# Scan input products and combine products on GpSimd from DMA-spread rows, one tile of decays

### What does this kernel compute?

```python
xz = x @ W_in; x_in, z = split(xz)                  # 512 channels each
u = silu(causal_conv4(x_in) + conv_b)
dt_lr, Bm, Cm = split(u @ W_xproj)                  # 16, 16, 16 columns
delta = softplus(dt_lr @ W_dt + b_dt)
dA = exp(delta[..., None] * A)                      # decay, 16 states per channel
dBu = (delta * u)[..., None] * Bm[:, :, None, :]    # input product
h = dA_t * h + dBu_t                                # scan over 512 tokens
y_t = sum_n h * C_t
out = ((y + D_skip * u) * silu(z)) @ W_out

combine = route(x, gate)                            # top 4 of 16 experts, 0 elsewhere
down = silu(x @ expert_up) @ expert_down            # for each of 16 experts
moe_out = sum_e combine[:, e] * down[e]
shared = silu(x @ shared_up) @ shared_down
```

### What does the change do?

The products with rows of B (input) and with rows of `comb` (combine) move from VectorE to GpSimd. ScalarE copies the 16 rows of B, and later the 16 rows of `comb`, to SBUF and stores them in DRAM; the sync engine's queue loads each row back, spread over 128 partitions, into a ring of two tiles (`b_wide`, `comb_wide`). Those loads, and the loads of the next block's x, now stand in one program order on that queue. The scan state `hs` gets two buffers, the decays `dA` keep one tile per channel block instead of two. TensorE no longer spreads B and `comb`. The experts' matmuls and the router share one PSUM bank (`UP_BANK`); the convolution reads PSUM directly and is done in steps 7 to 10 of the round; the token projection's second half takes two steps, not four.

```diff
+B_SLOTS = 2
+COMB_SLOTS = 2
...
-    if -1 <= k < KSTEP - 1:
-        parts.append(("B", k + 1))
...
+    b_wide = sb("b_wide", [P, B_SLOTS, S])
+    dA = sb("dA", [P, 2, S])
+    comb_wide = sb("comb_wide", [P, COMB_SLOTS, S])
+    b_dram = nc.dram_tensor("b_dram", [NS, S], F32, kind="Internal").ap()
+    comb_dram = nc.dram_tensor("comb_dram", [E, S], F32, kind="Internal").ap()
...
-    dA = view(0, 2, 2, S)
-    hs = view(2048, 2, S)
-    hC = view(3072, 2, 2, S)
+    hs = view(0, 2, 2, S)
+    hC = view(2048, 2, 2, S)
...
-            for b in range(1, B):
-                load_x(b, 0)
-                load_x(b, 1)
+            def load_b(b, k):
+                if k >= B_SLOTS:
+                    sp.wait_ge(scan_pool.sem, scan_pool.at(b, f"dBu{k - B_SLOTS}"))
+                elif b:
+                    sp.wait_ge(scan_pool.sem, scan_pool.at(b - 1, f"dBu{k - B_SLOTS + KSTEP}"))
+                if k == 0:
+                    sp.wait_ge(b_stored, 16 * (b + 1))
+                n = k % NS
+                sp.dma_start(b_wide[:, k % B_SLOTS, :], b_dram[n:n + 1, :].to_broadcast([P, S])).then_inc(b_loaded[k % B_SLOTS], 16)
+            def load_comb(m, e):
+                j = SC + e
+                if e >= COMB_SLOTS:
+                    sp.wait_ge(expert_pool.sem, expert_pool.at(m, f"c{j - COMB_SLOTS}"))
+                elif m:
+                    sp.wait_ge(expert_pool.sem, expert_pool.at(m - 1, f"c{j - COMB_SLOTS + E}"))
+                if e == 0:
+                    sp.wait_ge(comb_stored, 16 * (m + 1))
+                sp.dma_start(comb_wide[:, e % COMB_SLOTS, :], comb_dram[e:e + 1, :].to_broadcast([P, S]))\
+                    .then_inc(comb_loaded[e % COMB_SLOTS], 16)
+            COMB_FROM = TURN_AT + B_SLOTS
+            for b in range(B):
+                for k in range(KSTEP):
+                    load_b(b, k)
+                    if b + 1 < B and k == B_SLOTS:
+                        load_x(b + 1, 0)
+                    if b + 1 < B and k == B_SLOTS + 3:
+                        load_x(b + 1, 1)
+                    if b and k >= COMB_FROM:
+                        load_comb(b - 1, k - COMB_FROM)
...
+            G = nc.gpsimd
+            def scan_input(b, k):
+                half = k // NS
+                if k <= 1:
+                    pool.wait_ge(entry_vector.sem, entry_vector.at(b, f"{'du0' if k == 0 else 'delta1'}"))
+                if k == NS:
+                    pool.wait_ge(entry_vector.sem, entry_vector.at(b, "du1"))
+                if k >= 2:
+                    pool.wait_ge(scan_vector.sem, scan_vector.at(b, f"hC{k - 2}"))
+                pool.wait_ge(b_loaded[k % B_SLOTS], 16 * ((KSTEP // B_SLOTS) * b + k // B_SLOTS + 1))
+                G.tensor_tensor(hs[:, k % 2], du[:, 2 * half:2 * half + 2, :], spread_over(b_wide[:, k % B_SLOTS, :], 2), ALU.mult)\
+                    .then_inc(scan_pool.sem, 1)
+            def weigh(m, j):
+                e = j - SC
+                pool.wait_ge(expert_vector.sem, expert_vector.at(m, f"a{j}"))
+                pool.wait_ge(comb_loaded[e % COMB_SLOTS], 16 * ((E // COMB_SLOTS) * m + e // COMB_SLOTS + 1))
+                G.tensor_tensor(m_act[:, j % 2, :], m_act[:, j % 2, :], comb_wide[:, e % COMB_SLOTS, :], ALU.mult)\
+                    .then_inc(expert_pool.sem, 1)
+            def rnd(b, before):
+                for k in range(KSTEP + 2):
+                    if k < KSTEP:
+                        scan_input(b, k)
+                    if before and SC <= k - 2 - MOE_AT < MOE:
+                        weigh(b - 1, k - 2 - MOE_AT)
...
             def scan_step(b, k):
                 half, n = divmod(k, NS)
-                if k <= 1:
-                    act.wait_ge(entry_vector.sem, entry_vector.at(b, f"delta{k}"))
-                if k >= 2:
-                    act.wait_ge(scan_vector.sem, scan_vector.at(b, f"scan{k - 2}"))
+                if k == 0 or k == NS:
+                    act.wait_ge(entry_vector.sem, entry_vector.at(b, f"delta{half}"))
                 for i in range(2):
                     c = 2 * half + i
-                    last = A.activation(dA[:, k % 2, i, :], delta[:, c, :], ACT.Exp, scale=a_neg[:, c, n:n + 1])
-                last.then_inc(scan_scalar.sem, 1)
+                    if k:
+                        act.wait_ge(scan_vector.sem, scan_vector.at(b, f"scan{k - 1}{i}"))
+                    A.activation(dA[:, i, :], delta[:, c, :], ACT.Exp, scale=a_neg[:, c, n:n + 1]).then_inc(scan_scalar.sem, 1)
...
             def scan_first(b, k):
-                half = k // NS
-                dve.wait_ge(scan_tensor.sem, scan_tensor.at(b, f"B{k}"))
...
-                V.tensor_tensor(hs, du[:, 2 * half:2 * half + 2, :], spread_over(ps[:, 2, :], 2), ALU.mult)\
-                    .then_inc(scan_vector.sem, 1)
-                dve.wait_ge(scan_scalar.sem, scan_scalar.at(b, f"dA{k}"))
-                dve.wait_ge(scan_vector.sem, scan_vector.at(b, f"dBu{k}"))
+                dve.wait_ge(scan_pool.sem, scan_pool.at(b, f"dBu{k}"))
                 for i in range(2):
-                    last = V.tensor_tensor_scan(hs[:, i, :], dA[:, k % 2, i, :], hs[:, i, :], 0.0, ALU.mult, ALU.add)
-                last.then_inc(scan_vector.sem, 1)
+                    dve.wait_ge(scan_scalar.sem, scan_scalar.at(b, f"dA{k}{i}"))
+                    V.tensor_tensor_scan(hs[:, k % 2, i, :], dA[:, i, :], hs[:, k % 2, i, :], 0.0, ALU.mult, ALU.add)\
+                        .then_inc(scan_vector.sem, 1)
...
             def expert_step(m, j):
                 dve.wait_ge(expert_scalar.sem, expert_scalar.at(m, f"th{j}"))
-                V.scalar_tensor_tensor(m_act[:, j % 2, :], m_act[:, j % 2, :], 1.0, ps[:, 4, :], ALU.add, ALU.mult)\
+                V.scalar_tensor_tensor(m_act[:, j % 2, :], m_act[:, j % 2, :], 1.0, ps[:, UP_BANK, :], ALU.add, ALU.mult)\
                     .then_inc(expert_vector.sem, 1)
-                if j >= SC:
...
-                    V.tensor_tensor(m_act[:, j % 2, :], m_act[:, j % 2, :], ps[:, 5, :], ALU.mult).then_inc(expert_vector.sem, 1)
```

More of the change, by code:

```diff
@@ L218, in mamba_and_experts @@
                         + ["proj"])
-    scan_scalar = Steps(sem("scan_scalar"), [f"dA{k}" for k in range(KSTEP)])
+    scan_scalar = Steps(sem("scan_scalar"), [f"dA{k}{i}" for k in range(KSTEP) for i in range(2)])
+    scan_pool = Steps(sem("scan_pool"), [f"dBu{k}" for k in range(KSTEP)])
     scan_vector = Steps(sem("scan_vector"), [n for k in range(KSTEP) for n in
-                                             [f"dBu{k}", f"scan{k}"] + (["skip0", "gated0"] if k == NS else []) + [f"hC{k}"]]
+                                             [f"scan{k}0", f"scan{k}1"] + (["skip0", "gated0"] if k == NS else []) + [f"hC{k}"]]
                         + ["skip1", "gated1", "res"])
+    b_stored, comb_stored = sem("b_stored"), sem("comb_stored")
+    b_loaded = [sem(f"b_loaded{i}") for i in range(B_SLOTS)]
+    comb_loaded = [sem(f"comb_loaded{i}") for i in range(COMB_SLOTS)]
     route_tensor = Steps(sem("route_tensor"), ["mean", "var", "inv", "gate", "turn"])
-    route_scalar = Steps(sem("route_scalar"), ["sq", "std", "e", "comb_t"])
+    route_scalar = Steps(sem("route_scalar"), ["sq", "std", "e", "comb_row"])
     route_vector = Steps(sem("route_vector"), ["xc", "inv", "xn", "s1", "s", "p0", "p1", "p2", "p3", "p4", "p5", "gs", "ggt", "geq",
@@ L285, in _ @@
                 sp.dma_start(dst, src).then_inc(experts_loaded, 16)
-            for b in range(1, B):
-                load_x(b, 0)
-                load_x(b, 1)
+            def load_b(b, k):
[27 more added lines that the diff above has]
+                        load_comb(b - 1, k - COMB_FROM)
+                if b:
+                    for e in range(KSTEP - COMB_FROM, E):
+                        load_comb(b - 1, e)
+            for e in range(E):
+                load_comb(B - 1, e)
             sp.wait_ge(front_tensor.sem, front_tensor.at(B - 1, "tok"))
@@ L294, in _ @@
         def _(pool):
+            G = nc.gpsimd
[22 more added lines that the diff above has]
+                        weigh(b - 1, k - 2 - MOE_AT)
             pool.wait_ge(front_tensor.sem, front_tensor.at(0, "tok"))
             pool.dma_start(down_w[:], a["down"].rearrange("e p o -> p e o")).then_inc(down_loaded, 16)
+            rnd(0, False)
+            with pool.Fori(1, B) as b:
+                rnd(b, True)
+            for j in range(SC, MOE):
+                weigh(B - 1, j)
         @block.scalar
@@ L329, in first_tap @@
[L329 to L335, removed]
+                for c in range(DC):
+                    if at == 7 + c:
+                        act.wait_ge(front_tensor.sem, front_tensor.at(n, f"x{c}"))
+                        A.activation(u_raw[:, c, :], ps[:, 6 + c % 2, :], ACT.Identity, scale=taps[:, c, TAPS - 1:TAPS],
+                                     bias=tap_b[:, c:c + 1]).then_inc(front_scalar.sem, 1)
@@ L337, in entry @@
+                for i in range(2):
```

(80 more changed lines are left out.)

183 lines of the change are left out of this document (70 added, 113 removed).

### Where does the old version spend its time?

How to read it: one execution, slowest core, us unless ns; L and a number is a source line. 1 busy time by engine, 2 the same in 40 slices (tenths; PEclk the granted TensorE clock), 3 DMA queues, 4 the chain that set the end, 5 groups by cost and what they waited for, 6 DMA issues and landing times. The chain is left out here.

```text
span 2833.3 us, 20673 instructions
## 1 busy us (share of the span) xinstructions
PE 2471.3 (87%) x6116; PEld 1071.5 (38%) x6116; DVE 2183.7 (77%) x2352; ACT 810.4 (29%) x1138; POOL 45.7 (2%) x32
## 2 busy tenths in 40 slices
PE   6776899889988988988998896798899999798999
PEld 2322433433343333333334332234344444343443
DVE  2898999899899989989989998995445999753000
ACT  2432432432342243243233323231132000120121
POOL 0000000000000000000000000000000000320000
PEclk8888899999999989999999997998999999999999
DMA  4000000000000000000000000000100000448231
GB/s 160 30 0 0 30 1 0 30 0 0 15 15 0 0 30 0 0 20 11 0 6 24 0 0 0 0 0 0 38 0 1 0 0 0 175 165 317 77 108 52
DMA packets 30190, 92.71 MB, mean 33 GB/s; under 512 B 6096, under 2 KB 17160, under 8 KB 23200
## 3 DMA queue, kind: packets, MB, share of 16 engines
q1 hardware_dynamic: 25264, 65.67, 6.8%
q10 hardware_dynamic: 2304, 16.78, 1.4%
q0 software_dynamic: 2544, 9.44, 0.9%
HBM read 67.76 MB, written 24.12 MB: 32 GB/s over the span
## 5 line engine op out<-in xcount | busy, mean ns | idle before, releaser
L719 DVE TENSOR_TENSOR_SCAN scan_region<-scan_region 128x512 f32<-128x512 f32 x512 | 599.0, 1211 | 13.8 <-ACT scan_region L366 0.9
L427 PE MATMUL ps<-scan_region,ident 128*128 128x512 f32 x1024 | 535.7, 649 | 3.0 <-DVE scan_region L727 3.0
L366 ACT ACTIVATE scan_region<-delta,a_neg 128x512 f32<-128x512 f32 x512 | 340.8, 713 | 618.8 <-DVE scan_region L719 617.8
L427 PE MATMUL ps<-bc,pick_state 96*128 96x512 bf16 x512 | 207.6, 409 | 166.6 <-DVE scan_region L727 152.5
L714 DVE TENSOR_TENSOR scan_region<-du,ps 128x1024 f32<-128x1024 f32 x256 | 312.3, 1220 | 27.9 <-PE ps L427 15.8
L727 DVE TENSOR_TENSOR scan_region<-scan_region,ps 128x1024 f32<-128x1024 f32 x256 | 311.1, 1215 | 12.2 <-DVE route_region L817 3.6
L427 PEld LDWEIGHTS ps<-scan_region,ident 128*128 128x128 f32 x1024 | 214.7, 210 | 182.6 <-issue 159.2
L427 PE MATMUL ps<-mx,up_w 128*128 128x512 f32 x512 | 252.0, 615 | 11.5 <-DVE m_act L747 11.5
L427 PE MATMUL ps<-m_act,down_w 128*128 128x512 f32 x512 | 239.6, 592 | 0.3 <-DVE m_act L752 0.3
L427 PEld LDWEIGHTS ps<-bc,pick_state 96*128 96x128 bf16 x512 | 53.1, 104 | 382.8 <-DVE scan_region L727 265.2
L387 ACT ACTIVATE m_act<-ps 128x512 f32<-128x512 f32 x160 | 95.4, 596 | 310.0 <-PE ps L427 310.0
(11 more groups left out here) (206 smaller groups left out, 2624.3 us busy)
## 6 DMA issues: line engine op xcount, KB each, us to landing
tw<-in_tw_dram SPq DMA_DIRECT2D x16, 1024.0 KB, 12.7
own_w<-mixed ACTq DMA_DIRECT2D x16, 1024.0 KB, 8.2
tw<-own_w SPq DMA_DIRECT2D x16, 1024.0 KB, 7.3
x_in<-in_x_dram SPq DMA_DIRECT2D x15, 1024.0 KB, 5.0
out_dram<-x_in POOLq DMA_DIRECT2D x8, 512.0 KB, 7.7
part_w<-base_part POOLq DMA_DIRECT2D x6, 512.0 KB, 6.6
w_base<-part_w SPq DMA_DIRECT2D x48, 64.0 KB, 4.4
up_w<-in_up_dram SPq DMA_DIRECT2D x1, 2048.0 KB, 10.5
```

What stands on the lines that cost most here:

```text
L366: last = A.activation(dA[:, k % 2, i, :], delta[:, c, :], ACT.Exp, scale=a_neg[:, c, n:n + 1])
L427: return nc.tensor.matmul(o, w, x, start=first, stop=last)
L719: last = V.tensor_tensor_scan(hs[:, i, :], dA[:, k % 2, i, :], hs[:, i, :], 0.0, ALU.mult, ALU.add)
```

### How long did it take before?

| what | value |
|---|---|
| time, median of 2 (lowest to highest) | 2835.08 us (2832.26 to 2837.9) |
| span of the profiled execution | 2833.3 us |
| PE busy | 2471.3 us, 87% |
| DVE busy | 2183.7 us, 77% |
| ACT busy | 810.4 us, 29% |
| POOL busy | 45.7 us, 2% |
| 850 to 1000 us (inside the rounds) | PE 137.07, DVE 137.68, ACT 41.79, POOL 0.00 of 150 us; granted clock 0.98 |

### Faster or slower?

New time over old: 1.171, so slower.

The changed kernel takes 3319.36 us (3317.51 to 3321.22) against 2835.08 us: 1.171 times as long, with an interval of 1.169 to 1.174. The profiled execution has a span of 3315.7 us.

A forecast was written before the change was run, and what follows sets the result against it. Eight scan rounds, VectorE and TensorE both near 90% busy, neither alone setting the end. 20 (x) + 8 (late steps) - 9 (early steps) = +19 us in each of seven rounds, 133 us, about 2970 us, range 2850 to 3110.

The forecast's parts named there:

- waits for x: Start of a round: TensorE waits for x, loaded between ring rows; 12 us first half, 8 us second, in seven rounds.
- exclusion: Input products on GpSimd stand behind VectorE's scans, both reading SBUF; early gain gone, about 3030 us; one chance in three.
- The early steps' saving: Early steps of a round: products leaving VectorE save 0.7 us in each of 13 steps, 9 us a round.
- The late steps' loop: Last 16 steps: combine product, load, input product and signals take 7.4 us against about 6.9, 8 us a round.
- The rival of a faster kernel: Whole kernel: x lands before TensorE needs it, rows arrive in 2.5 us; about 2700 us; chance of faster 0.09.

### Why was the prediction right in its direction and too small?

The kernel lost 484 us where 133 were forecast. No single cause makes it: three losses of like size, undone one after another, give 530 us. They are 189 us of waits for x; 171 us when the input product goes back to VectorE, so that GpSimd's products no longer hold VectorE's scans (exclusion); and 170 us of the ring's order and the single tile of decays. The waits for x are the largest by a little; exclusion is the one for which the forecast had a saving. 530 is 46 more than 484, and the kernel with all three undone is 46 us faster than the kernel before. The parts depend on the order in which they are undone: put back last, the input product gives 156 us and not 171. The 156 us are the cleaner price of exclusion, since VectorE there hardly waited for GpSimd's product any more (21 us in all), while the 171 hold a shorter loop of the ring as well.

**The wait for x was the right mechanism, sized a third too low.** Forecast: x is now asked for between rows of the ring, and TensorE stands waiting for it before it spreads the first row of C over the partitions, and again before the third; 20 us in each of seven rounds, 140 us. With x asked for a round earlier the kernel went from 3319.4 to 3130.6 us, 189 us. In the middle rounds the gap between rounds fell from 53.2 to 39.3 us, step 2 from 18.0 to 5.7 and step 3 from 11.0 to 8.3: 29 us. Two terms were low: 1 MB took 6.9 us to land beside the ring's rows, where 5.0 before had led to 5.5; and the product that releases the second half was put at 2.1 us and took 3.2 beside the scan. They make about 4 of the 9 us that were missing, and the 2.7 us of step 3 stood in no term; the rest wasn't parted.

**The early steps' saving didn't come; this is the step that failed.** Forecast: the products that leave VectorE save 0.7 us in each of 13 early steps, 9 us a round, as if a product on GpSimd and a scan on VectorE ran at once. Steps 4 to 15 rose from 80.0 to 96.3 us. Of these 16.3 us, 7.8 are the convolution, which the change moved there from later steps; the other 8.5 are a loss where a saving was forecast. An input product on GpSimd and a scan didn't run at once. In a step of the first round with nothing else in it the pair of scans took 4.44 us instead of 2.34, so that the step took 5.7 us instead of 5.1 although 1.22 us of work had left it. Three runs show it. With x early and the product back on VectorE every one of 512 scans took 1.20 to 1.23 us, steps 4 to 15 took 89.0 us, about the 80.0 of before and the convolution's 7.8, and the kernel 171 us less than with x early alone. With GpSimd filling the tile instead of computing it, the fill ran beside the scan, the pair took 2.33 us and the step 3.6. With the decays in two tiles the scans stayed at 2.0 us. So GpSimd's reading is what collides, not its writing and not the tile in which the decays lie. The Trainium skill (SBUF — State Buffer, Who interferes with whom) says just this: a VectorE instruction with two SBUF inputs contends with a GpSimd instruction that reads SBUF, not with one that only writes it, and the one that comes second is blocked. The trace agrees, by the 2.33 and 4.44 us, and for the order by the late steps: there the combine product started first and kept its 1.27 us, and the pair of scans took 3.30.

**Exclusion was underweighted.** The prediction named it, with one chance in three and at 60 us. The pairing isn't a matter of luck: VectorE's product with a row of C frees the buffer that the next GpSimd product writes, and the same moment starts the next scan, so product and scans met in every plain step. The price was 156 us or somewhat more, not 60, since it was counted as a lost saving of the early steps, while 2.1 us went into the scans themselves. That the kernel would be slower was forecast for two reasons that held, x and the ring, but the sum lay 350 us too low.

**The late steps' loop was right; what it was compared with was not.** Forecast: combine product, load, input product and signals make a loop of 7.4 us in the last 16 steps, against 6.9 before, 8 us a round. Measured: a loop of 1.27 + 2.36 us of products and about 4 us of waiting, 7.5 us. But before it was 6.67 us and not 6.9, so the last 16 steps lost 13.6 us a round and not 8. In those 6.67 us stood the convolution, which the change moved out; without it a step before took about 6.2 us (an estimate: 7.8 us over 16 steps), and the loss is about 21 us a round. The prediction had no term for that move.

**The single tile of decays was not priced.** ScalarE can make the next decays only when the scan has ended, and the expert's activation stands behind them in its order: 1.27 us of waiting in most expert steps, 220 us in all. Two tiles alone gave back only 39 us, for in the late steps the wait for the row took its place. With x early, two tiles and the rows of combine weights asked for one step later, late steps fell to 6.3 us and the kernel by 186 us against x early alone. A loop that ended as late as another had hidden it.

**The rival of a faster kernel**, about 2700 us with x and rows in time, was not near: rows took 3.4 us to land and the products collided. With x early, the row order and the decays mended, and the input products still on GpSimd, the kernel took 2945.1 us; with the input product on VectorE as well it took 2789.3 us.

What stays open: how the 170 to 186 us divide between row order and decays, since row order wasn't tried alone; which of the kept parts gives the 46 us; and what TensorE's clock took. Its granted clock, as a mean over the span, fell from 0.942 to 0.881 of full speed, and the matmuls that read x took 747 ns in the mean instead of 657. It was 0.924 in the kernel of 2789.3 us, which is faster than the kernel before at 0.942, so a lower clock alone doesn't make the loss; its share wasn't measured.

### What carries over to other kernels?

Before work is moved to GpSimd, look at what VectorE does in the same moment. Where its instruction took both inputs from SBUF (here the scan, with decay and state), a GpSimd product took its place in time and not one beside it. Beside VectorE's products with a row of C, which read one input from PSUM, it ran at no cost to either (1.21 and 2.36 us). Count what a queue's program order makes of loads: x behind the rows of a ring waited for the ring's consumers, and a row of one ring behind a row of another left a ring of two with one row. Where two waits end at the same time, undoing one shows little: here the decays alone gave 39 us, decays and row order together 186 (with x early); undo both before one is called cheap. Before stages are compared, look for work that the change moved from one to another, as the convolution's 7.8 us here.

### What did the runs show of the hardware?

- Time in which an instruction is blocked by the other engine is recorded as its busy time. VectorE's busy time rose by 18 us though 400 us of work had left it, with scans of 1.19 to 3.37 us; part of a busy engine's time was waiting. A product of two columns on GpSimd is recorded with as little as 0.18 us, and with 1.04 us where it started inside a scan, up to the scan's end.
- GpSimd's product took 2.36 us for 1024 columns and 1.27 us for 512 where no scan ran, 3.2 us for 1024 where it started inside one. A fill of 1022 columns took 0.94 to 0.96 us with a scan beside it and without.
- The order decided who waited: a combine product that started 0.16 us before a pair of scans kept its 1.27 us and the pair took 3.30 instead of 2.34; an input product that started 0.16 us after a scan took 3.20, and the pair 4.44.
- A row of 2 KB, spread by DMA over 128 partitions, landed in 3.4 us; 1 MB of x took 5.0 us in the kernel before and 6.9 beside the rows.
